# Attention: products with values four blocks behind the scores, six buffers of probabilities, and another order of the row units

## The chip, the cores and the metric

The kernel runs on one core of a Trainium2 chip. The metric is device microseconds (us) of the whole program. The engines are PE (TensorE: matrix products and transposes), DVE (VectorE), ACT (ScalarE), POOL (GpSimd) and SP (SyncE, which here issues every DMA).

## The reference, cut to what matters

A transformer block with causal attention and a soft mixture of experts. Input x has 8 batches of 1024 tokens of width 256; attention has 16 heads of 16.

```
qkv    = layernorm(x) @ W_packed + b_packed           # q, k, v: 8 x 16 heads x 1024 x 16
scores = q @ k.T / 4, masked causally
attn   = softmax(scores) @ v
x      = x + layernorm(attn @ W_out + b_out)
# then the mixture: logits = layernorm(x) . phi, softmax over the batches (dispatch) and over the
# slots (combine), slots @ W + b, combined; x + layernorm(of that)
```

The change touches the attention alone.

## The kernel before

The program runs in stages: `project_qkv`, `attend`, `close_attention`, `dispatch_and_experts`, `combine`. Only `attend` (L395) is changed. `project_qkv` has written q and k to DRAM as three bf16 parts each, and v.

`attend` works on *quads*: four heads of one batch, 32 quads in all, numbered q. Matrix products of a quad are of three kinds.

- **Row units** (`row_unit`, L712, product in L717) compute scores with queries on the partitions, only to find each query's maximum. A quad has 48 units, 4 heads times the pieces of 8 query tiles; a tile qt needs (qt+1)*128 keys, in pieces of at most 512. Each unit goes to one of four PSUM buffers `row_ps` (unit u to buffer u % 4). DVE reduces it (`reduce_unit`, L637: L643 for a piece without the diagonal, L648 with the mask) and releases the buffer through `row_used`.
- **Score blocks** (`scores`, L731, product in L738) compute scores again, transposed (keys on the partitions), with the maxima already subtracted: three extra rows of q, the *shift*, hold the negative maxima in bf16 parts. A quad has 12 blocks, here s0 to s11, in the order of `blocks` (L454): s0 to s7 for queries 512 to 1023, s8 to s11 for queries 0 to 511. They are 512, 512, 512, 512, 512, 384, 256, 128 and 512, 384, 256, 128 queries wide; each is four products (h = 0 to 3, one for each head) into a ring of three PSUM buffers `col_ps`, so that the product of h=3 waits for the exponential of h=0 of its own block. ACT takes the exponential (L608) into the block's buffer of `probs`. In blocks with the diagonal POOL sets what lies above it to zero (L593).
- **Products with values** (`pv`, L742, product in L757) multiply block k of `probs` with v into `o_ps`: here pv0 to pv11. After pv7 and after pv11 ACT copies `o_ps` out (`evacuate`, L611, copy in L616); pv8, and pv0 of the next quad, wait for that copy, since there is one `o_ps`. In ACT's own order the copy stands between two blocks of exponentials.

PE's order is written out by hand. One *body* (L761) per quad has 12 *steps* of `ORDER` (L467): a score block and the product with values that stands `PV_LAG` = 3 blocks behind it. So body q begins with s3 of quad q beside pv0, has s11 beside pv8 as its step 8 (steps count from 0), and then s0, s1, s2 of the next quad (written s0', s1', s2') beside pv9, pv10, pv11. Between the four products of a score block stand row units of quad q+2, as many as `paced_rows` (L474) gives, which spreads them by columns: 2, 4, 4, 3, 3, 5, 4, 2, 2, 6, 5, 8 units in steps 0 to 11. None stands beside a product with values. The first 30 bodies have row units, the last two none.

Units come in the order of query tiles 7, 6, 5 ... 0 (L442); in a tile of more than 512 keys four units of 512 columns come first and then four of the rest:

```
units += [(qt, h, 0, min(n, HALF)) for h in range(QUAD)]
if n > HALF:
    units += [(qt, h, HALF, n - HALF) for h in range(QUAD)]
```

The maxima of quad q+2, made in body q, are split into three bf16 parts by DVE at that body's end (`split_maxima`). In the next body PE transposes them right behind row unit `TURN_AT` = 12 (`turn`, L723) into the last 64 columns of that unit's PSUM buffer, so the unit has to be at most 448 wide: unit 12 is the first of 384. DVE reduces that unit and copies the turned shift to `shift_T` (L659), and SP issues a DMA of it (24 KB) into the extra rows of q (`load_shift`, L537). PE waits for that DMA ahead of s0' (L776).

SP's order in a body: the DMA of the result of the body before (L544), in some bodies one small transfer of denominators (L554, L558), then for quad q+3 twelve DMAs of 128 KB (L531) and one of 512 KB of values (`att_v`, L533), which wait until quad q-1 is wholly used (`probs_used` of the last buffer), and then `load_shift` (L539). All of them go out on one queue.

Of the kernel before, what the change touches and what calls it, by code (L numbers as in the profile page):

```python
# [36 lines left out]
class Place:  # L37
# [11 lines left out]
    def sb(self, name, shape, dt=F32):  # L49
        return self.stack.enter_context(self.nc.sbuf_tensor(f"{self.prefix}_{name}", shape, dt))  # L50
# [4 lines left out]
    def sem(self, name):  # L55
        s = self.stack.enter_context(self.nc.semaphore(f"{self.prefix}_{name}"))
        self.all_sems.append(s)
        return s

    def sems(self, name, n):  # L60
        return [self.sem(f"{name}{i}") for i in range(n)]
# [333 lines left out]
def attend(nc, parts_in, v_in, identb, mask, out_T, inverse_out):  # L395
# [5 lines left out]
    with Place(nc, "att") as place:  # L401
# [5 lines left out]
        NROW = 4  # L407
        masked_rows = [sb(f"masked_rows{i}", [P, HALF], BF16) for i in range(NROW)]
        gate = sb("gate", [1, 2])
        NPROB = 4  # L410
        probs = [sb(f"probs{i}", [P, QUAD, HALF]) for i in range(NPROB)]
        o_sb = sb("o_sb", [P, 2, HALF])
        den, inverse = sb("den", [P, P]), sb("inverse", [P, P])
        QT = S // P
# [15 lines left out]
        col_ready, col_used = sems("col_ready", NCOL), sems("col_used", NCOL)  # L430
        probs_masked, probs_used = sems("probs_masked", NPROB), sems("probs_used", NPROB)
        o_out = sem("o_out")
# [6 lines left out]


        units = []
        for qt in reversed(range(QT)):  # L442
            n = (qt + 1) * P
            units += [(qt, h, 0, min(n, HALF)) for h in range(QUAD)]
            if n > HALF:
                units += [(qt, h, HALF, n - HALF) for h in range(QUAD)]
        NU = len(units)
        RING = NU // NROW
        TURN_AT = 12
        TURNED = (slice(0, SHIFT_ROWS * QUAD * QT), slice(HALF - P // 2, HALF))  # L450
        assert NROW == QUAD and NU % NROW == 0 and TURN_AT % NROW == 0 and units[TURN_AT][3] <= HALF - P // 2

# [3 lines left out]
        COLS = NB * QUAD // NCOL  # L456
        BLKS = NB // NPROB

# [4 lines left out]

        PV_LAG = 3
        ORDER = [((0, k), k - PV_LAG) for k in range(PV_LAG, NB)] + [((1, k), NB - PV_LAG + k) for k in range(PV_LAG)]  # L467

        def block_columns(k):
            c, kt = blocks[k]  # L470
            first = max(0, kt * P - c * HALF)
            return c * HALF + first, first, HALF - first, kt * P >= c * HALF
# [15 lines left out]
        def masked_before(k):  # L488
            return sum(block_columns(j)[3] for j in range(k) if j % NPROB == k % NPROB)

        def gates_before(k):
            return sum(block_columns(j)[3] for j in range(k))

        GATES = gates_before(NB)
        MASKED = [masked_before(NB + i) for i in range(NPROB)]

        def use(q, u):
            return RING * q + u // NROW

        def turn_use(q):  # L500

            if isinstance(q, int) and q == B * NQUAD - 1:
                return use(q + 1, 0)
            return use(q + 1, TURN_AT)

# [8 lines left out]
        def ones_rows(g):  # L514

            return k_rows[g][SCORE_ROWS:P, :, :].rearrange("p h n -> p (h n)").bitcast(F32)

        place.start_sems()
        with nc.Block() as block:

            @block.sync
            def _(sp):
                def load(q, g, b, used=True):
                    tokens = bass.ds(b * S if isinstance(b, int) else sp.snap(b * S), S)

                    if used:
                        sp.wait_ge(probs_used[NPROB - 1], ONE + BLKS * (q - 3))
                    for rows, parts, base in ((q_rows[g], Q_PART, 0), (k_rows[g], K_PART, HEADS * HD)):
# [69 lines left out]
            def _(act):  # L598
                def exponentials(q, k):
                    _, first, width, diagonal = block_columns(k)  # L600
                    i = k % NPROB

                    act.wait_ge(probs_used[i], ONE + BLKS * q + k // NPROB)
                    for h in range(QUAD):
                        n = k * QUAD + h
                        slot = n % NCOL
                        act.wait_ge(col_ready[slot], ONE + COLS * q + n // NCOL + 1)
                        ins = act.activation(probs[i][:, h, 0:width], col_ps[slot][:, 0:width], ACT.Exp, scale=float(HD) ** -0.5)  # L608
                        ins.then_inc(col_used[slot], 1)
# [10 lines left out]
                for g in range(1, NQUAD):  # L620
                    act.activation(ones_rows(g), ones_rows(0), ACT.Copy).then_inc(ones_copied, 1)
                for k in range(PV_LAG):
                    exponentials(0, k)
# [12 lines left out]
            def _(dve):  # L636
                def reduce_unit(q, u, before):  # L637
# [6 lines left out]
                    else:  # L644
                        if not (isinstance(q, int) and q == 0 and u < NROW):
# [3 lines left out]
                                                       out if k0 else NEG, ALU.add, ALU.max, out)  # L649
                    if before is not None and u == TURN_AT:  # L650

# [59 lines left out]
            def _(pe):  # L711
                def row_unit(q, g, u):  # L712
# [5 lines left out]
                                    k_rows[g][0:SCORE_ROWS, h, k0:k0 + width], start=True, stop=True)  # L718
                    if u == TURN_AT and not (isinstance(q, int) and q == 0):
                        ins = turn(q - 1)  # L720
                    ins.then_inc(row_ready[slot], 1)

                def turn(q):  # L723
                    pe.wait_ge(shift_ready, ONE + q + 1)
                    return pe.transpose(row_ps[0][TURNED].bitcast(BF16), shift[:, :, :].rearrange("p a b -> p (a b)"), identb[:, :])
# [65 lines left out]
                pe.wait_ge(ones_copied, ONE + NQUAD - 1)  # L791
                for k in range(PV_LAG):
                    for h in range(QUAD):
# [819 lines left out]
def block_kernel(nc, x, w_packed, b_packed, w_out, b_out, phi, w_exp, b_exp, out):  # L1613
    B, S, E = x.shape
    scratch = lambda name, shape, dt=F32: nc.dram_tensor(name, shape, dt).ap()
    parts = scratch("parts", (3, 2 * E, B * S), BF16)
    v_ones = scratch("v_ones", (B, P, S // P, 2 * E))
    att_T = scratch("att_T", (B, 2 * E, S))
    x1 = scratch("x1", (B, S, E))
    inverse = scratch("inverse", (B, HEADS, S))  # L1620
    logits = scratch("logits", (B, S, phi.shape[1] * phi.shape[2]))
    y = scratch("y", (B, phi.shape[1] * phi.shape[2] // P, P, E))
    with Place(nc, "all") as place:
        ident = place.sb("ident", [P, P])
        identb = place.sb("identb", [P, P], BF16)
        with Place(nc, "mask") as m:
            mask = m.sb("mask", [P, P])
            load_constants(nc, place, ident, identb, mask)
            project_qkv(nc, x, w_packed, b_packed, ident, parts, v_ones)
            attend(nc, parts, v_ones, identb, mask, att_T, inverse)  # L1630
        row_max = place.sb("row_max", [P, S // P, B])
        with Place(nc, "moe") as moe:

            xfT_sb = moe.sb("xfT", [P, E // P, B * S])
            phi_sb = moe.sb("phi", [P, E // P, phi.shape[1] * phi.shape[2]])
            xf_sb = moe.sb("xf", [P, B * S // P, E])
            close_attention(nc, x, att_T, w_out, b_out, ident, inverse, x1, (xfT_sb, xf_sb, phi_sb), phi)
            dispatch_and_experts(nc, (xfT_sb, xf_sb, phi_sb, row_max), x, phi, w_exp, b_exp, ident, y, logits)
        combine(nc, logits, row_max, y, x1, ident, out)
# [21 lines left out]
```

## Time and profile before

| | |
|---|---|
| median of 3 runs | 2935.86 us (2934.59 to 2937.24) |
| profiled execution | 2931.5 us, span 2929.8 us from the first to the last instruction |
| TensorE clock, mean over the span | 0.964 of full speed |
| busy share of the span | PE 93%, DVE 78%, ACT 50%, POOL 26% |
| row units on PE (L717) | 1536 products, 428.6 us busy |
| score blocks on PE (L738) | 1536 products, 438.4 us busy |
| products with values on PE (L757) | 3072 instructions, 328.4 us busy |
| exponentials on ACT (L608) | 1536, 662.0 us busy |

Busy times of PE count a matrix product up to its modelled end, while the next one already streams: three products of 512 columns that follow each other show 0.81 us together and 0.22 us from start to start. So a wait on PE is read here from the starts of two rows and the columns between them (512 columns 0.215 us, 384 0.163, 256 0.11, 128 0.055).

### The profile page before, as it was taken

Reading aid. Unit: us, or ns where it says so; the run is one execution under the profiler, and the core shown is the slowest. Engines: PE = TensorE matmul, PEld = TensorE weight load, DVE = VectorE, ACT = ScalarE, POOL = GpSimd, SP = SyncE. Lnnn points to the kernel's source line nnn. Section 1 sums busy time; section 2 is a strip of 40 time slices with the busy share of each in tenths; the row PEclk is TensorE's granted clock in tenths of the full one; section 3 lists DMA queues with packets and bytes.
Section 4 is the critical chain, followed back from the end, with each engine's and each line's share of the span. In section 5 each row is a group of like instructions: output and inputs, shape, how many; then the busy total and the mean of one; then the engine's idle time right before and its main releaser. Section 6 shows DMA issues by size and latency. Waiting matters only on the chain. (4 is left out here: it accounts for less than half of the span.)

```text
span 2929.8 us, 51256 instructions
## 1 busy us (share of the span) xinstructions
PE 2716.0 (93%) x19008; PEld 1948.8 (67%) x19008; DVE 2286.1 (78%) x4927; ACT 1461.2 (50%) x2532; POOL 749.0 (26%) x850
## 2 busy tenths in 40 slices
PE   7978999999999998476999999999999986999998
PEld 4642333333333332255999999999999975999997
DVE  7978888988989884286888888888888854666664
ACT  4541777777777777254222223222222313666664
POOL 4540221212222121263223222322322220111111
PEclk9985999999999999798999999999999997999999
DMA  6876464655546460573434544444454435666663
GB/s 208 271 242 97 74 111 84 102 92 94 99 86 108 87 102 25 165 242 115 88 98 107 130 107 107 103 101 99 107 132 105 108 85 204 209 224 209 226 208 111
DMA packets 349745, 385.94 MB, mean 132 GB/s; under 512 B 18868, under 2 KB 299832, under 8 KB 339000
## 3 DMA queue, kind: packets, MB, share of 16 engines
q1 hardware_dynamic: 349496, 382.67, 50.8%
q8 instruction: 150, 2.46, 0.4%
q14 instruction: 99, 0.81, 0.1%
HBM read 221.91 MB, written 159.91 MB: 130 GB/s over the span
## 5 line engine op out<-in xcount | busy, mean ns | idle before, releaser
L608 ACT ACTIVATE att_probs<-att_col_ps 128x512 f32<-128x512 f32 (+3 forms) x1536 | 662.0, 496 | 264.7 <-PE att_col_ps L738 246.3
L1249 PE MATMUL disp_ring<-moe_phi,moe_xfT 128*128 128x128 f32 x4096 | 482.7, 277 | 9.7 <-ACT disp_kept L1216 7.1
L1237 POOL TENSOR_TENSOR disp_probs<-disp_probs,disp_inverse 128x1024 f32<-128x1024 f32 x128 | 301.4, 2355 | 736.7 <-DVE disp_inverse L1173 736.7
L1221 ACT ACTIVATE disp_probs<-disp_probs 128x1024 f32<-128x1024 f32 x128 | 135.3, 1057 | 699.9 <-DVE disp_probs L1157 699.9
L1262 PE MATMUL disp_slots_ps<-disp_probs,moe_xf 128*128 128x128 f32 x4096 | 478.3, 275 | 2.7 <-POOL disp_probs L1237 2.7
L1249 PEld LDWEIGHTS disp_ring<-moe_phi,moe_xfT 128*128 128x128 f32 x4096 | 471.7, 193 | 10.7 <-ACT disp_kept L1216 7.7
L1262 PEld LDWEIGHTS disp_slots_ps<-disp_probs,moe_xf 128*128 128x128 f32 x4096 | 469.9, 192 | 4.6 <-POOL disp_probs L1237 3.1
L717 PE MATMUL att_row_ps<-att_k,att_q 96*128 96x512 bf16 (+3 forms) x1536 | 428.6, 339 | 41.7 <-DMA att_k<-parts 25.0
L738 PE MATMUL att_col_ps<-att_q,att_k 99*128 99x512 bf16 (+3 forms) x1536 | 438.4, 332 | 18.3 <-ACT att_probs L608 17.7
L738 PEld LDWEIGHTS att_col_ps<-att_q,att_k 99*128 99x128 bf16 x1536 | 147.2, 97 | 383.1 <-issue 180.4
L1596 PE MATMUL comb_o_ps<-comb_y_both,comb_hi 128*128 128x512 f32 x1024 | 374.3, 404 | 11.2 <-DVE comb_lo L1527 11.2
L643 DVE TENSOR_REDUCE att_mx<-att_row_ps 128x1 f32<-128x512 f32 x512 | 322.8, 682 | 47.2 <-PE att_row_ps L717 46.7
L757 PE MATMUL att_o_ps<-att_probs,att_v 128*32 128x512 f32 (+3 forms) x3072 | 328.4, 500 | 0.0
L648 DVE CUSTOM_DVE_ANT_0 att_masked_rows<-att_row_ps,att_wide_mask,att_mx 128x256 bf16<-128x256 f32 (+3 forms) x512 | 257.4, 545 | 49.0 <-PE att_row_ps L717 44.6
L1598 PE MATMUL comb_o_ps<-comb_y_both,comb_lo 128*128 128x256 f32 x1024 | 287.3, 281 | 0.0
L717 PEld LDWEIGHTS att_row_ps<-att_k,att_q 96*128 96x128 bf16 x1536 | 146.7, 98 | 188.0 <-DVE att_mx L648 69.0
L1151 DVE TENSOR_REDUCE disp_batch_max<-disp_ring 128x128 f32<-128x1024 f32 x128 | 156.6, 1223 | 123.9 <-PE disp_ring L1249 123.9
L1527 DVE TENSOR_TENSOR comb_lo<-comb_turned,comb_hi 128x1024 fp32r<-128x1024 f32 x128 | 156.4, 1223 | 120.5 <-ACT comb_hi L1445 120.5
L1168 DVE TENSOR_REDUCE disp_total<-disp_probs 128x128 f32<-128x1024 f32 x128 | 247.7, 1935 | 0.8 <-issue 0.8
L592 POOL TENSOR_TENSOR att_gate<-att_gate 1x1 f32<-1x1 f32 x256 | 46.9, 183 | 776.1 <-ACT att_probs L608 776.1
L1596 PEld LDWEIGHTS comb_o_ps<-comb_y_both,comb_hi 128*128 128x128 f32 x1024 | 193.1, 189 | 49.6 <-DVE comb_lo L1527 11.5
L648 DVE CUSTOM_DVE_ANT_0 att_masked_rows<-att_row_ps,att_wide_mask 128x256 bf16<-128x256 f32 (+3 forms) x512 | 215.2, 486 | 8.8 <-PE att_row_ps L717 8.7
(116 smaller groups left out, 3422.5 us busy)
## 6 DMA issues: line engine op xcount, KB each, us to landing
logits<-disp_kept SPq DMA_DIRECT2D x128, 512.0 KB, 5.3
comb_rows<-logits SPq DMA_DIRECT2D x64, 1024.0 KB, 5.4
parts<-qkv_parts SPq DMA_DIRECT2D x64, 384.0 KB, 2.8
att_q<-parts SPq DMA_DIRECT2D x192, 128.0 KB, 5.1
att_k<-parts SPq DMA_DIRECT2D x192, 128.0 KB, 7.6
v_ones<-qkv_v_ones SPq DMA_DIRECT2D x16, 1024.0 KB, 5.7
att_v<-v_ones SPq DMA_DIRECT2D x32, 512.0 KB, 10.1
att_T<-att_o_sb SPq DMA_DIRECT2D x32, 512.0 KB, 3.1
```

Source lines behind the costliest of these rows:

```text
L608: ins = act.activation(probs[i][:, h, 0:width], col_ps[slot][:, 0:width], ACT.Exp, scale=float(HD) ** -0.5)
L643: ins = dve.tensor_reduce(out, row_ps[slot][:, 0:n], AX.X, ALU.max)
L648: ins = dve.tensor_tensor_reduce(masked_rows[slot][:, 0:n], row_ps[slot][:, 0:n], wide_mask[:, S - n:S], 1.0, out if k0 else NEG, ALU.add, ...
L717: ins = pe.matmul(row_ps[slot][:, 0:width], q_rows[g][0:SCORE_ROWS, h, qt * P:(qt + 1) * P], k_rows[g][0:SCORE_ROWS, h, k0:k0 + width], st ...
L738: pe.matmul(col_ps[slot][:, 0:width], k_rows[g][0:SCORE_ROWS + SHIFT_ROWS, h, kt * P:(kt + 1) * P], q_rows[g][0:SCORE_ROWS + SHIFT_ROWS, h ...
L757: ins = pe.matmul(o_ps[h * HPAD:(h + 1) * HPAD, first:HALF], v_ones[g][:, kt, h * HPAD:(h + 1) * HPAD], probs[i][:, h, 0:width], start=(kt ...
L1168: step.done(dve.tensor_reduce(total[:, :], buf(t).rearrange("p b n -> p n b"), AX.X, ALU.add))
L1237: pool.tensor_tensor(probs[t % NPROB][:, :, :], probs[t % NPROB][:, :, :], inverse[t % 2][:, :].unsqueeze(1).to_broadcast([P, B, P]), ALU. ...
L1249: ins = pe.matmul(ring[slot][:, b, :], xfT[:, e, b * S + t * P:b * S + (t + 1) * P], phi_sb[:, e, bass.ds(c * P, P)], start=(e == 0), stop ...
L1262: ins = pe.matmul(slots_ps[:, e, b, :], xf[:, b * MT + t, e * P:(e + 1) * P], probs[t % NPROB][:, b, :], start=(t == 0 and b * P % HALF == ...
L1596: pe.matmul(o_ps[t % 2][:, :], hi[s][:, c, :], y_both[k][:, at, :, :].rearrange("p i e -> p (i e)"), start=(at == 0), stop=(at == CHUNKS - ...
L1598: ins = pe.matmul(o_ps[t % 2][:, 0:E], lo[s][:, c, :], y_both[k][:, at, 0, :], start=False, stop=(at == CHUNKS - 1), skip_group_check=True)
```

## The change

Three things are changed, all in `attend`.

1. `NPROB` goes from 4 to 6: six buffers of `probs`, 8 KB of each partition for each. Block k uses buffer k % 6.
2. `PV_LAG` goes from 3 to 4. Body q now begins with s4 beside pv0 and has s11 beside pv7, s0' beside pv8, s1', s2', s3' beside pv9, pv10, pv11. Before body 0 stand four score blocks in place of three.
3. Row units begin with query tile 6 (896 keys: four units of 512 columns and four of 384), then tile 7 (1024 keys: eight units of 512), then 5 to 0 as before. `TURN_AT` goes from 12 to 4, which is the first unit of 384 in the new order.

By `paced_rows` the steps then have 2, 4, 4, 2, 4, 4, 4, 2, 3, 6, 5, 8 row units. From unit 16 on the units are the same as before.

```diff
-        NPROB = 4
+        NPROB = 6
...
-        for qt in reversed(range(QT)):
+        for qt in (QT - 2, QT - 1, *reversed(range(QT - 2))):
...
-        TURN_AT = 12
+        TURN_AT = 4
...
-        PV_LAG = 3
+        PV_LAG = 4
```

## Rows read from the trace of the kernel before

**Rows 1.** Busy times in a stretch: us, then each engine (instructions), PEclk, DMA share, GB/s.
```profile
272.00:1136.00 864.00, 841.25 (x5803) 298.75 (x5801) 763.96 (x2592) 653.51 (x1512) 183.55 (x480) 0.99 0.50 89
```
**Rows 2.** Timeline, PE: start us, us, engine, line, output<-inputs; first and last turn of 30.
```profile
289.48 0.22 PE L725 MATMUL att_row_ps<-all_identb,att_shift 128*96 128x128 bf16 x1
...
1116.09 0.22 PE L725 MATMUL att_row_ps<-all_identb,att_shift 128*96 128x128 bf16 x1
```
**Rows 3.** Timeline, PE, steps 6 to 9 of the body that began at 594.03.
```profile
609.00 0.56 PE L717 MATMUL att_row_ps<-att_k,att_q 96*128 96x256 bf16 x3
609.40 0.49 PE L738 MATMUL att_col_ps<-att_q,att_k 99*128 99x384 bf16 x2
...
611.33 0.55 PE L738 MATMUL att_col_ps<-att_q,att_k 99*128 99x256 bf16 x3
...
612.46 0.41 PE L738 MATMUL att_col_ps<-att_q,att_k 99*128 99x128 bf16 x2
612.70 0.22 PE L717 MATMUL att_row_ps<-att_k,att_q 96*128 96x128 bf16 x1
613.29 0.23 PE L738 MATMUL att_col_ps<-att_q,att_k 99*128 99x128 bf16 x1 [0.37 <-ACT att_probs L608]
613.45 1.06 PE L757 MATMUL att_o_ps<-att_probs,att_v 128*32 128x512 f32 x8
614.45 0.39 PE L738 MATMUL att_col_ps<-att_q,att_k 99*128 99x512 bf16 x1
```
**Rows 4.** Timeline, PE: step 0 of the same body, and its end.
```profile
594.91 0.38 PE L717 MATMUL att_row_ps<-att_k,att_q 96*128 96x512 bf16 x1
595.31 0.39 PE L738 MATMUL att_col_ps<-att_q,att_k 99*128 99x512 bf16 x1
...
622.18 0.43 PE L757 MATMUL att_o_ps<-att_probs,att_v 128*32 128x128 f32 x8
622.54 0.39 PE L738 MATMUL att_col_ps<-att_q,att_k 99*128 99x512 bf16 x1
```
**Rows 5.** Timeline, ACT, of the same body, and two PE rows that release it.
```profile
602.08 0.28 PE L738 MATMUL att_col_ps<-att_q,att_k 99*128 99x256 bf16 x1
602.46 1.42 ACT L608 ACTIVATE att_probs<-att_col_ps 128x256 f32<-128x256 f32 x4 [0.56 <-PE att_col_ps L738]
...
604.28 0.23 PE L738 MATMUL att_col_ps<-att_q,att_k 99*128 99x128 bf16 x1
604.61 0.28 ACT L608 ACTIVATE att_probs<-att_col_ps 128x128 f32<-128x128 f32 x1 [0.73 <-PE att_col_ps L738]
...
612.45 0.62 ACT L616 ACTIVATE att_o_sb<-att_o_ps 128x512 f32<-128x512 f32 x1
612.92 0.91 ACT L608 ACTIVATE att_probs<-att_col_ps 128x128 f32<-128x128 f32 x4
```
**Rows 6.** Timeline, SP, of the same body: the DMA of values and that of the shift.
```profile
601.75 0.65 SPq L533 DMA_DIRECT2D att_v<-v_ones  x1
604.60 0.75 SPq L539 DMA_DIRECT2D att_q<-att_shift_T  x1
```
**Rows 7.** The values' DMA, issue and landing, in the first and last of 28 bodies.
```profile
317.22 0.56 SPq L533 DMA_DIRECT2D att_v<-v_ones  x1
DMA to landing us min/median/max: 9.2/9.2/9.2
...
1086.77 0.56 SPq L533 DMA_DIRECT2D att_v<-v_ones  x1
DMA to landing us min/median/max: 8.5/8.5/8.5
```
**Rows 8.** Busy times while a shift's DMA of the first body runs by itself.
```profile
292.50:292.80 0.30, 0.30 (x6) 0.13 (x3) 0.30 (x2) 0.00 (x0) 0.30 (x2) 1.00 0.23 49
```
**Rows 9.** Timeline: ACT ahead of body 0, and PE at the end of the stage.
```profile
272.62 7.71 ACT L608 ACTIVATE att_probs<-att_col_ps 128x512 f32<-128x512 f32 x15 [55.61 <-PE att_col_ps L738]
...
1181.18 2.36 PE L757 MATMUL att_o_ps<-att_probs,att_v 128*32 128x512 f32 x32
```

## The prediction

> **What bounds the kernel now.** I read the busy times of the attention stage first, then PE's timeline of one body, then ACT's and SP's beside it. In the 864 us from the first score to the last row unit PE is busy 841, DVE 764 and ACT 654 [rows 1]: PE bounds the stage, DVE is 88% busy. The work is periodic: from the turn of body 0 to that of body 29 are 826.6 us, 28.50 for each body [rows 2], so one body read closely stands for 30.
>
> In that body (594.03 to 622.54, the start of the next s3 [rows 4]) I subtract from each distance of two starts the columns that stream between them. A switch to and from a product with values costs some 0.25 us in all 12 steps; it stays. What is left are waits on ACT and on DVE. The reader is to see in [rows 3]: 0.08 us at 609.00 (three row units of 256 need 0.33 and take 0.40), some 0.06 between 611.33 and 612.46, then 0.13 and 0.53 ahead of 613.29, where the last product of s11 waits for an exponential (0.37 of it is in the view's bracket). That is 0.80 us. The cause of the largest is in ACT's rows: the copy of `o_ps` starts at 612.45, the exponentials of s11 only at 612.92 [rows 5], and three short products of s11 give PE nothing to do until then. Step 0 has the same copy ahead of a wide block: there the wait is 0.40 - 0.21 = 0.19 us, from 594.91 to 595.31 [rows 4]. From 614.45 to 622.54, steps 9 to 11, are 8.09 us [rows 3, 4], in part waits for row buffers that DVE still holds.
>
> **The change, part by part.**
>
> *Lag of four.* No product goes or comes; steps 0 to 8 hold s0' in place of s3 (both 512 wide), the same pv0 to pv8, and by the front's counts the same 29 units. So only waits can differ. Steps 9 to 11 have the same widths on both sides and the same units, so they keep 8.09 us. New step 8 is s0' behind the copy of pv7, with row units behind its products 0, 2 and 3: for its first two units what step 0 is now, s4 behind the copy of pv11. I give it step 0's wait, 0.19. New step 6 (s10 beside pv6): product 3 is ready after 3 x 0.11 + 4 x 0.11 = 0.77 us and needs the exponential of product 0, which starts 0.38 behind it [rows 5], takes about 0.43 (four take 1.42) and is seen 0.09 later: 0.90, a wait of 0.13. New step 7 (s11 beside pv7): ready after 3 x 0.055 + 2 x 0.215 = 0.60, needed 0.33 + 0.28 [rows 5] + 0.09 = 0.70: a wait of 0.10. Sum 0.42 for 0.80: **0.38 us less in each body, 11.4 us in 30**. Bounds: nothing saved, if ACT is as late as now; all 0.80 gone, 24 us.
>
> *The first blocks and the last.* Ahead of body 0 stand four more exponentials of 512 columns, where 15 take 7.71 us [rows 9]: 4 x 0.51 = 2.1 us more, with no row unit beside them. In the last quad the same 2.1 us are missing, but there pv8 has to wait for a copy, 0.62 [rows 5], that now comes behind s11, and for its release, by estimate 0.5 with the rest of pv7, between products that follow each other without a gap today (2.36 us [rows 9]). I take 1.0 back: **1.1 us more**. Bounds 0 and 2.
>
> *Six buffers.* Block k would need pv of block k-6 done, today k-4; PE's order has done it before in both, so no exponential waits and nothing is gained. Reload of quad q+3 still waits for all of quad q-1. 0; were the two buffers what lets the lag of four run at all, they are its price, 16 KB of each partition.
>
> *Order of row units and the turn.* Each quad has the same units. DVE meets eight masked units of 512 and 384 in another order, its sum is the same. Turn and DVE's copy move from step 3 to step 1; the unit that carries the turn reuses the buffer of unit 0, reduced behind `split_maxima`, so the shift is there when PE comes. 0 on PE and DVE. Queued behind the turn on PE is all the rest; if it waited, everything would. A body has one turn and one copy before and after, so below and above 0 stand only waits of row buffers; I price them in the third rival.
>
> *The shift's DMA.* Here the order matters. SP can now issue it as soon as the loads of quad q+3 are out: right behind the values' DMA, at 602.4, not 604.6 [rows 6], no earlier, since SP issues in order. But s0' now starts earlier too. Without a wait, step 9 begins at 20.42 - 0.38 = 20.04 us into the body, and step 8, which takes 6 x 0.215 + 0.055 + 0.19 + 0.1 + 1.0 and small gaps = 2.70, at 17.34; today s0' begins at 20.42. The loads begin where they did, and the values' DMA in front lands at 611.95 = 17.9 us into the body (issue plus 10.2 us for this one). In 28 bodies with loads I added each landing to its issue (first and last: 317.22 + 9.2 is 17.43 into body 1, 1086.77 + 8.5 is 16.67 into body 28 [rows 7]): 16.2 to 18.4, mean 17.5. When the shift itself lands the trace does not say; it was never waited for, so before 20.4. Its own 24 KB take 0.5 us at 49 GB/s [rows 8], on a small part of the engines. From both sides: half a us ahead of the values' landing, when its engines finish their share early, or with it. A PE that waits starts step 8 at landing + 0.07, and loses less of the copy's wait later (it then needs 2.55 to step 9): the body is max(28.12, landing + 0.07 + 10.64). Summed over the 28 bodies what exceeds 28.12 is 1.6 us with the shift 0.5 us before the values, 4.7 with 0.2 before, 8 with it together. I take the middle: **4.7 us**. Further out, 0.5 us behind the values, 15 us.
>
> Beside this row a rule of the Trainium skill (page "DMA: Bandwidth & Descriptors", section "Queues, rings and completion order") speaks against moving the issue: a DMA from SP is split over at most 16 rings, each ring is consumed in order, and the completion lands only after earlier writes of that engine. By it an earlier issue behind the same loads brings nothing, and with engines that finish apart the shift may land before or behind the values; by the rule alone the sum keeps its ends, and no row here shows the shift's landing.
>
> *Sum.* -11.4 + 1.1 + 4.7 = -5.6. The profiled execution, 2931.5 us (span 2929.8 and 1.7 around it), becomes 2925.9; the median of the runs lies 4.4 above the profiled one, so I forecast **2930.3 us** for it.
>
> **Rivals.**
>
> *The shift is always in time.* If its few engines finish their part of the values early, the 4.7 falls away: -10.3, 2925.6. For it: 24 KB only, on few engines. Against it: 2 MB in front of it on the same queue, and landings near 17.5 against a need at 17.34.
>
> *The shift's DMA becomes the bound, and the kernel slower.* Place: PE's wait ahead of s0' in step 8, with all later products behind it and DVE running dry. It decides from the point where landing + 10.71 exceeds 28.50, that is 17.79 on the mean, 0.3 behind the values' mean landing. If the shift comes 0.7 us behind the values (its own 0.5 and a late receipt), the sum over bodies is 23 us: -10.3 + 23 = 13 more, 2949. For it: in order behind the loads. Against it: the share that it needs is small, and its receipt need not await engines on which it has no part.
>
> *DVE takes what PE gives.* The waits turn up as waits for row buffers in steps 4 to 6, where four masked 512s now stand in front of four unmasked ones and the 256s: 2935.9 + 1.1 = 2937. For it: DVE 88% busy. Against it: 3 us free in each body.
>
> **How the numbers follow.** Forecast (2926 to 2936) 0.50; shift in time 0.22; DVE 0.15; shift late 0.13. A change under 0.2% (5.9 us) can't be told from none: faster is below 2930.0, slower above 2941.7. Of the forecast's 0.50 lie 0.22 below 2930.0 and 0.28 above; with the shift in time faster has 0.44. Slower are three quarters of the last case, 0.10; the rest, 0.46, is no difference. The range holds the shift in time with 4 us for the estimates of waits, and some of the late case: 2921 to 2942.
>
> **What would show it.** Turns 28.1 to 28.4 us apart, not 28.50. Ahead of the last product of s11 a wait of about 0.1 us, no longer 0.5; ahead of that of s0' about 0.2. Right or wrong on the shift: waits of s0' for DMA `att_q<-att_shift_T`, none before, in some 15 of 28 bodies, 5 us together. A PE that idles on DVE in steps 4 to 6, turns further apart than 28.50, or no DMA wait at all, would each prove a term wrong.

## The result, and the profile after

| | before | after |
|---|---|---|
| median of 6 runs each | 2935.61 us (2932.97 to 2937.24) | 2947.98 us (2945.62 to 2958.82) |
| ratio, 95% interval | | 1.0048 [1.0032, 1.0064] |
| profiled execution, span | 2931.5, 2929.8 us | 2946.14, 2944.4 us |
| mean clock of the span | 0.964 | 0.963 |

The kernel became 12.4 us slower. The forecast was 2930.3 us and the range ended at 2942; the time is that of the rival that I gave 0.13, the shift's DMA as the bound (2949).

All of it is in the attention stage. Its last copy of `o_ps` began at 1183.61 us before and at 1200.55 after, 16.9 later; from there to the end the program took 2.3 us less, a stretch in which nothing was changed. Three views of the kernel after answer to [rows 1 to 3]. First the busy times of the stage, in the columns of [rows 1], and the first and last turn from PE's timeline:

```profile
272.00:1150.00 878.00, 839.10 (x5773) 296.38 (x5774) 760.60 (x2570) 655.84 (x1507) 183.38 (x480) 0.99 0.50 87
```
```profile
285.65 0.22 PE L725 MATMUL att_row_ps<-all_identb,att_shift 128*96 128x128 bf16 x1
...
1130.15 0.22 PE L725 MATMUL att_row_ps<-all_identb,att_shift 128*96 128x128 bf16 x1
```

PE, DVE and ACT have as much to do as before in a stage that is 14 us longer: what came is idle time. The turns are (1130.15 - 285.65) / 29 = 29.12 us apart, where they were 28.50 [rows 2]. The view of waits names it (what waited, for what: us in total, times, longest):

```profile
PE att_col_ps L738 <- DMA att_q<-att_shift_T: 27.9, 26, 2.1
...
PE att_col_ps L738 <- ACT att_probs L608: 6.6, 20, 0.6
```

The first line is new: 26 of 28 bodies wait for the shift, 1.07 us on the mean. The second is what the lag was to remove, and it removed most of it. The same group before:

```profile
PE att_col_ps L738 <- ACT att_probs L608: 17.7, 50, 0.6
```

So both movements that the prediction spoke of are there; the larger one was mis-sized.

One body shows how the wait comes about. This is body 16 after, which began at 746.60: SP's issues of the values and of the shift, the time to landing of the values, and PE's rows from the end of step 7 into step 8.

```profile
753.76 0.71 SPq L533 DMA_DIRECT2D att_v<-v_ones  x1
754.52 0.77 SPq L539 DMA_DIRECT2D att_q<-att_shift_T  x1
DMA to landing us min/median/max: 11.0/11.0/11.0
```
```profile
763.57 0.43 PE L757 MATMUL att_o_ps<-att_probs,att_v 128*32 128x128 f32 x8
765.53 0.39 PE L738 MATMUL att_col_ps<-att_q,att_k 99*128 99x512 bf16 x1 [1.54 <-DMA att_q<-att_shift_T]
...
767.65 1.94 PE L757 MATMUL att_o_ps<-att_probs,att_v 128*32 128x512 f32 x8
```

The shift was issued 8 us into the body, 9.5 us before PE was through with step 7, and that helped nothing: the values in front of it landed at 753.76 + 11.0 = 764.76, and PE was released at 765.53, 0.77 later. Over the 26 waiting bodies the release came 0.73 us behind the values' landing on the mean (-0.28 to 1.27). The last row holds a second cost, told at the end: these eight instructions take 1.06 us in other bodies, here 1.94.

What the DMA engines do in these microseconds is in the busy times (columns of [rows 1]; the last two are the DMA engines' share and GB/s):

```profile
763.50:764.20 0.70, 0.49 (x10) 0.16 (x8) 0.70 (x2) 0.65 (x4) 0.27 (x2) 1.00 0.58 127
764.20:764.75 0.55, 0.00 (x0) 0.00 (x0) 0.41 (x1) 0.46 (x1) 0.55 (x2) 1.00 0.00 0
764.75:765.50 0.75, 0.00 (x0) 0.00 (x0) 0.00 (x0) 0.00 (x0) 0.17 (x1) 1.00 0.00 0
```

From 764.20 on nothing is transferred any more. The values count as landed 0.55 us later and the shift 1.3 us later: PE waits for the completion of a transfer whose data has already gone.

### The profile page after: what moved, and what is told of

Its sections match the earlier page's. It is cut to its first block and busy times, and to the rows that moved or that the text cites. A ratio compares the mean times of both kernels' runs of the same rounds, so it can differ in the third digit from the quotient of the medians.

```text
span 2944.4 us, 51260 instructions
## 1 busy us (share of the span) xinstructions
PE 2714.6 (92%) x19008; PEld 1947.9 (66%) x19008; DVE 2285.3 (78%) x4927; ACT 1466.2 (50%) x2532; POOL 747.5 (25%) x850
## 5 line engine op out<-in xcount | busy, mean ns | idle before, releaser
L738 PE MATMUL att_col_ps<-att_q,att_k 99*128 99x512 bf16 (+3 forms) x1536 | 437.0, 333 | 35.2 <-DMA att_q<-att_shift_T 27.9
```

Source lines behind the costliest of these rows:

```text
L738: pe.matmul(col_ps[slot][:, 0:width], k_rows[g][0:SCORE_ROWS + SHIFT_ROWS, h, kt * P:(kt + 1) * P], q_rows[g][0:SCORE_ROWS + SHIFT_ROWS, h ...
```

## The experiments

### Which part: the lag, or the order of the units?

**The shift's DMA ahead of the loads.** The change is kept whole; SP only issues the shift before the loads of quad q+3.

```diff
+                    if not (b == B - 1 and g == NQUAD - 1):
+                        load_shift(q + 1, (g + 1) % NQUAD)
                     if three:
                         load(q + 3, (g + 3) % NQUAD, b + (g + 3) // NQUAD)
-                    if not (b == B - 1 and g == NQUAD - 1):
-                        load_shift(q + 1, (g + 1) % NQUAD)
```

> The changed kernel with one thing moved: SP issues the shift's DMA ahead of the thirteen loads of a body instead of behind them (the loads then go out some 4 us later). Theory A (the lag itself pays, and what costs is that the shift's DMA completes behind the loads in front of it on SP's queue): no wait of s0' for the shift, turns 28.06 us apart as in the first bodies of the changed kernel, 0.44 us less than before in each of 30 bodies and 1 to 2 us more at the ends: 2923 to 2925 us. Rival B (the shift's own DMA is slow to complete, wherever it stands): waits stay, 2940 or more. Rival C (loads that go out later come too late for the next body): no wait for the shift but waits of row units for DMA, 2935 or more.

2919.44 us, median of 6 runs (2916.77 to 2925.46), beside 2934.61 for the kernel before: ratio 0.9948 [0.9934, 0.9963]. No product waits for the shift. This kernel is better than both. From its timeline of PE, the turns, and steps 7 and 8 of one body:

```profile
286.05 0.22 PE L725 MATMUL att_row_ps<-all_identb,att_shift 128*96 128x128 bf16 x1
...
636.16 0.33 PE L738 MATMUL att_col_ps<-att_q,att_k 99*128 99x128 bf16 x2
636.42 0.42 PE L757 MATMUL att_o_ps<-att_probs,att_v 128*32 128x128 f32 x8
636.77 0.39 PE L738 MATMUL att_col_ps<-att_q,att_k 99*128 99x512 bf16 x1
...
637.65 0.38 PE L717 MATMUL att_row_ps<-att_k,att_q 96*128 96x512 bf16 x1
638.05 0.39 PE L738 MATMUL att_col_ps<-att_q,att_k 99*128 99x512 bf16 x1
638.28 0.22 PE L717 MATMUL att_row_ps<-att_k,att_q 96*128 96x128 bf16 x1
638.43 1.07 PE L757 MATMUL att_o_ps<-att_probs,att_v 128*32 128x512 f32 x8
...
1099.87 0.22 PE L725 MATMUL att_row_ps<-all_identb,att_shift 128*96 128x128 bf16 x1
```

The turns are 813.82 / 29 = 28.06 us apart, 0.44 less than before. s0' follows pv7 at once (636.42 to 636.77), and before its last product PE waits 638.05 - 637.65 - 0.215 = 0.19 us for the exponential of product 0: the wait that the prediction carried over from step 0. The 0.53 ahead of the last product of s11 [rows 3] is 0.05 now. So the lag has a real gain; in the kernel after the wait for the shift takes it back and more, and the last turn stands at 1130.15 in place of 1099.87.

**The order of the units alone**, on the kernel before: query tile 6 first and `TURN_AT` 4, with four buffers and a lag of three.

```diff
-        for qt in reversed(range(QT)):
+        for qt in (QT - 2, QT - 1, *reversed(range(QT - 2))):
...
-        TURN_AT = 12
+        TURN_AT = 4
```

> The kernel before with the third part of the change alone: row units begin with the 896-key tile and the turn comes at unit 4; lag of three and four buffers as before. Theory A: nothing, 2934 to 2937, turns 28.50 apart, since s0' still begins at 20.4 us and the shift lands by 18.5. Rival (the new order of the row units makes PE wait for row buffers): turns further apart, 2940 or more.

2938.26 us (12 runs), ratio 1.0007 [0.9998, 1.0016]: no difference that the times show. No wait for the shift. The turns are 28.62 apart, 0.12 more than before, 3.6 us in 30 bodies, in small waits of PE for row buffers (0.07 and 0.06 us in the body that I read). The shift was issued earlier here too, and this brought nothing.

**The lag alone**, on the kernel before: six buffers and a lag of four, the old order and the turn at unit 12.

```diff
-        NPROB = 4
+        NPROB = 6
...
-        PV_LAG = 3
+        PV_LAG = 4
```

> The kernel before with the lag of four and six buffers alone; the order of the row units and the turn at unit 12 stay, so the shift's DMA is issued some 2 to 3 us later than in the changed kernel. Theory A (its landing is set by the loads in front, not by its issue): the same waits as in the changed kernel, 2945 to 2950. Rival (the issue sets the landing): 2 us more of wait in each of 28 bodies, 2990 or more.

2952.35 us (6 runs), ratio 1.0056 [1.0042, 1.0071]. Its row of the waits:

```profile
PE att_col_ps L738 <- DMA att_q<-att_shift_T: 23.7, 24, 1.9
```

Here SP issues the shift 11.3 us into the body, 2 to 3.6 us later than in the kernel after, and PE waits much the same (23.7 us in all, 27.9 there). By the updates of its semaphore in the kept traces the shift lands 18.3 us into the body on the mean in both kernels. So behind the loads the time of its issue does not set when it lands. A body without a wait takes 28.16 here and 28.06 with the new order: with a lag of four the order of the units gains 0.10, with a lag of three it lost 0.12. Both are under what times of the whole kernel can tell, and why the sign differs stays open.

### Why it is late: the queue's order, few engines, or the issue?

**The shift's DMA in three**, one for each of the three extra rows, so that more DMA engines carry it: in the kept traces the landing of the whole shift is three updates of its semaphore, that of each piece sixteen. The waits count three DMAs for one; all else is as after.

```diff
-                    sp.dma_start(q_rows[g][SCORE_ROWS:SCORE_ROWS + SHIFT_ROWS, :, :],
-                                 shift_T[:, :]).then_inc(shift_loaded[g], 16)
+                    for r in range(SHIFT_ROWS):
+                        sp.dma_start(q_rows[g][SCORE_ROWS + r:SCORE_ROWS + r + 1, :, :].rearrange("r h (c n) -> r (h c) n", n=P),
+                                     shift_T[r * QUAD * QT:(r + 1) * QUAD * QT, :]).then_inc(shift_loaded[g], 16)
```

> The changed kernel with the shift's DMA in three, one for each row of the shift, so that each can be spread over 16 DMA engines instead of 3; its place behind the loads stays. If the 0.75 us that the shift lands behind the values on the mean are its own time on few engines, the waits fall to about a third, 10 us in all, and the time to 2928 to 2932. If the shift just completes behind the loads however it is spread, the time stays at 2945 to 2949; three issues and three completions could make it 1 or 2 us more.

2963.82 us (5 runs), ratio 1.0113 [1.0094, 1.0133], the slowest of all. The wait grew:

```profile
PE att_col_ps L739 <- DMA att_q<-att_shift_T: 34.0, 26, 2.1
```

The last of the three lands 0.7 us behind the values on the mean, as late as the one did. So the time is not that of 24 KB on few engines, and the theory of few engines falls. Between the turns of bodies 0 and 29 PE's granted clock was at half for 8 stretches where the kernel after has 3, which is some of the further loss.

**The shift's DMA between the keys and the values**, otherwise as after.

```diff
                 def load(q, g, b, used=True, shift=False):
...
+                    if shift:
+                        load_shift(q - 2, (g - 2) % NQUAD)
...
-                        load(q + 3, (g + 3) % NQUAD, b + (g + 3) // NQUAD)
-                    if not (b == B - 1 and g == NQUAD - 1):
+                        load(q + 3, (g + 3) % NQUAD, b + (g + 3) // NQUAD, shift=True)
+                    elif not (b == B - 1 and g == NQUAD - 1):
```

> The changed kernel with the shift's DMA issued between the twelve loads of q and k and the 512 KB of values, so that only 1.5 MB stand in front of it. Theory A (each load in front costs it time on the one queue): the values take 1.8 us (512 KB at 290 GB/s), the shift lands that much earlier, near 16.4 us against a need at 17.4: waits in a few late bodies only, turns 28.06 to 28.2 apart, 2919 to 2924. Rival B (it completes when the whole stretch of transfers ends, whatever its place in it): waits as in the changed kernel, 2944 or more.

2919.9 us (6 runs), ratio 0.9949 [0.9937, 0.9962], as with the shift ahead of everything. One wait is left of 26:

```profile
PE att_col_ps L740 <- DMA att_q<-att_shift_T: 0.5, 1, 0.5
```

With twelve loads of 128 KB in front of it the shift is in time; with the 512 KB of values as well it is not. It is the transfers in front that set the landing. The margin is thin: by its semaphore the shift lands 16.6 us into the body on the mean, 1.7 earlier than in the kernel after, and s0' needs it at 17.33. No run shows the 290 GB/s of the expectation: from 750.00 to 764.20 in body 16 of the kernel after the engines moved 146 GB/s. What the runs show is that the values in front cost the shift 1.7 us, for the 1.8 expected.

**The shift's DMA on ACT's queue**, issued by ACT behind the exponentials of s6, 6.4 us into the body; the row is ACT's issue in one body.

```diff
-                    if not (b == B - 1 and g == NQUAD - 1):
-                        load_shift(q + 1, (g + 1) % NQUAD)
...
+                        if kv == 2 and not (b == B - 1 and g == NQUAD - 1):
+                            act.wait_ge(row_used[0], ONE + turn_use(q + 1) + 1)
+                            act.dma_start(q_rows[(g + 1) % NQUAD][SCORE_ROWS:SCORE_ROWS + SHIFT_ROWS, :, :],
+                                          shift_T[:, :]).then_inc(shift_loaded[(g + 1) % NQUAD], 16)
```
```profile
596.69 0.76 ACTq L630 DMA_DIRECT2D att_q<-att_shift_T  x1
```

> The changed kernel with the shift's DMA issued by ACT on its own queue, behind the exponentials of s6 at about 7 us into the body; SP issues the loads alone, as early as in the changed kernel. Theory A (it is the order on SP's queue that holds the shift back): it lands within some 3 to 5 us, no wait, 28.06 to 28.2 us from turn to turn (ACT has room for the issue in that step), 2919 to 2925. Rival D (the DMA engines are full until the loads end, and a second queue has to wait as well): waits of 0.5 us or more in most bodies, 2935 to 2948.

2925.73 us (6 runs), ratio 0.9959 [0.9945, 0.9973]; no product of s0' waits for the shift in the view of the waits. But theory A is right on the wait alone and not on the landing. By the updates of its semaphore the shift takes 9.0 us from issue to landing on the mean (5.6 to 11.0), not 3 to 5, where it takes 3.0 with nothing in front, as shown below. It lands 15.4 us into the body on the mean, at the latest at 17.38, with s0' due at 17.33. So the loads on SP's queue hold it up on a second queue as well, as rival D has it, though not to their end: it lands 2.7 us ahead of the values. It was also issued 2.1 us earlier than in the kernel after, and no run separates that from the other queue. The attention ends as early here as with the shift first (last copy begun at 1170.47 and 1171.46); the longer time comes from the rest of the program, which nothing here touches and which took 8.3 us more in the profiled execution.

### Was it late before, unseen?

**POOL waits for the shift, before the change.** In the kernel before nobody waits for the shift, and no view of the profile prints a landing for its DMA. Here POOL, which has nothing urgent there, waits for it ahead of the mask of block 9. Only the wait is added.

```diff
+                        if k == 9 and not (b == B - 1 and g == NQUAD - 1):
+                            pool.wait_ge(shift_loaded[(g + 1) % NQUAD], ONE + 16 * (b + (g + 1) // NQUAD + 1))
```

> The kernel before with one wait more, to make the shift's landing visible: POOL waits for the shift's DMA ahead of its mask of block 9, which is not needed until pv9, 4 us later. Theory A (the shift always landed about 0.7 us behind the values, which the trace of before could not show): POOL is released by the DMA at 17 to 19 us into a body, on the mean near 18.2, 0.5 to 1.0 behind the values' landing; time as before. Rival E (it was only the earlier issue in the changed kernel, right behind the values, that made it late): released at 17.3 or with the values, so that POOL hardly waits.

2937.01 us in one run, beside 2935.61, and the turns are 28.50 apart as before: the wait disturbs nothing. One body, which began at 593.31: SP's issues, the values' landing, and POOL's release.

```profile
600.92 0.76 SPq L533 DMA_DIRECT2D att_v<-v_ones  x1
...
603.87 0.76 SPq L539 DMA_DIRECT2D att_q<-att_shift_T  x1
DMA to landing us min/median/max: 10.6/10.6/10.6
```
```profile
612.79 0.18 POOL L594 TENSOR_TENSOR att_gate<-att_gate 1x1 f32<-1x1 f32 x1 [3.64 <-DMA att_q<-att_shift_T]
```

The values land at 611.52, 18.21 us into the body, and POOL is released at 19.48. In the 23 of 28 bodies in which POOL waited, the release came 17.5 to 19.6 us into the body, 18.3 on the mean, and 0.70 behind the values (-0.33 to 1.27); in the other five the shift was there before POOL came. So the shift was always this late; s0' began at 20.4 and did not see it. The kept trace of the kernel before says the same with no wait added: by the updates of its semaphore the shift landed 17.0 to 19.3 us into the body, 18.2 on the mean, and 0.66 behind the values (-0.17 to 1.23).

**POOL waits for a shift that goes first**, on the kernel with the shift ahead of the loads, ahead of block 5's mask (`k == 5` in the same two lines).

> The kernel with the shift's DMA ahead of the loads, and POOL waits for it ahead of its mask of block 5, which pv5 needs only 7 us later. It shows the shift's own time from issue (5.2 us into a body) to landing with nothing in front of it. If the DMA is quick by itself, as the 2.2 us of the 64 KB of denominators say, POOL is released at 7.3 to 7.8 us. If its 3 engines and its completion make it slow by themselves, at 8 to 9 us, and part of what it lands behind the values is its own.

2921.01 us in one run. In one body:

```profile
595.66 0.75 SPq L539 DMA_DIRECT2D att_q<-att_shift_T  x1
...
598.90 0.18 POOL L594 TENSOR_TENSOR att_gate<-att_gate 1x1 f32<-1x1 f32 x1 [4.80 <-DMA att_q<-att_shift_T]
```

598.90 - 595.66 = 3.2 us from issue to release; over 27 bodies 2.8 to 3.2. With nothing in front the shift lands 8.0 to 8.4 us into the body, 10 us before it does behind the loads. The packets and the semaphore in the kept trace divide these 3.0 us on the mean: 1.4 from the start of the issue to the first packet, 0.5 for the packets, 1.1 from the last packet to the landing.

### Can more be had?

**The order alone, with the shift first**, at a lag of three: the edits of the second experiment and of the first together.

> The kernel before (lag of three, four buffers) with the new order of row units, the turn at unit 4 and the shift's DMA ahead of the loads. Theory A: with a lag of three nothing waited for the shift, so its earlier landing brings nothing: 28.62 us from turn to turn as with the order alone, 2936 to 2940. Rival (loads that are spread differently, or the earlier shift, are what made the kernel with the shift first faster): 2925 or less.

2939.2 us (12 runs), ratio 1.0011 [1.0001, 1.0020]; turns 28.62 apart, as without the shift's move. An earlier landing has no worth of its own: it pays only where the lag has moved s0' in front of it.

**Row units paced by DVE's time**, on the kernel with the shift first: `paced_rows` spreads the units by what DVE needs for each in place of their columns, and 3% ahead.

```diff
-            columns = [width + 32 for _, _, _, width in units]
+            columns = [605 if k0 + width < (qt + 1) * P else (145 if k0 else 80) + 1.03 * width for qt, _, k0, width in units]
-            out = [sum(1 for n in range(NU) if sum(columns[:n]) + columns[n] / 2 <= sum(columns) * m / at) for m in marks]
+            out = [sum(1 for n in range(NU) if sum(columns[:n]) + columns[n] / 2 <= sum(columns) * m / at * 1.03) for m in marks]
```

> The kernel with the shift's DMA ahead of the loads, and row units paced by DVE's time for each kind of unit in place of columns, and 3% ahead, so that four masked 128-column units stand ahead of pv8 and not in a bunch behind it. What is left of waits in a body are 0.63 and 0.69 us, both for row buffers behind narrow units, because DVE idles some 1.0 us during pv8. If DVE's idle time is what they come from: 0.5 to 1.0 us less in each body, 27.1 to 27.6 from turn to turn, 2890 to 2905. If DVE or ACT is the bound by then (DVE works some 25.5 us of a body): 2915 to 2920, waits in other places.

2920.16 us (5 runs), ratio 0.9946 [0.9933, 0.9959]; turns 28.00 apart, 0.06 less, where 0.5 to 1.0 was expected. A miss: other waits took the place of those for row buffers. PE's waits of score products for exponentials rose from 6.3 us in 19 waits with the shift first to 13.8 in 48. One of them, in step 0 of a body, ahead of the last product of s4:

```profile
646.85 0.39 PE L738 MATMUL att_col_ps<-att_q,att_k 99*128 99x512 bf16 x1 [0.26 <-ACT att_probs L608]
```

## Why the prediction was wrong, point by point

- **Lag of four: right.** Predicted 0.38 us less in each body, measured 28.50 - 28.06 = 0.44 with the new order of the units, and 28.50 - 28.16 = 0.34 with the old one. The waits of the steps named were 0.19 for 0.19 predicted (s0'), 0.05 for 0.10 (s11), 0.06 for 0.13 (s10).
- **First blocks and last: right.** With the shift first, PE's first score block is 7.82 us ahead of body 0 (272.77 to 280.59), where it was 5.86 (271.91 to 277.77): 2.0 more, 2.1 predicted. From the start of body 30 to the start of the last copy are 45.34 us (1126.12 to 1171.46), where they were 46.46 (1137.15 to 1183.61): 1.1 less, 1.0 predicted.
- **Order of units and turn: 0 predicted,** 0.12 more at a lag of three, 0.10 less at four. No weight in the sum. That the turn's earlier issue brings nothing behind the same loads was argued and is now shown: an issue 2 to 3 us later left the wait much as it was.
- **DVE takes what PE gives: did not happen.** Without the wait for the shift the turns are 28.06 apart, and PE's waits for row buffers don't hold the bodies to 28.50.
- **The shift's DMA: the step that failed.** The term was 4.7 us, with the shift landing 0.2 us ahead of the values and the bounds from 0.5 ahead to together with them (1.6 and 8). It lands 0.7 behind them, beyond both, and 26 bodies wait where some 15 were forecast. Against the kernel with the shift first, the wait costs 30.7 us between the first and the last turn, and 29.1 at the end of the attention (1200.55 for 1171.46). The mechanism and the formula were right: the shift lands 18.3 us into the body on the mean, past the decision point of 17.79 that the third rival named, and its sum at 0.7 us behind (23 us of waits) gives 13 us more, where 12.4 were measured. (For 0.5 us behind, the same landings give 18 us by that formula, not the 15 of the prediction.) The agreement is closer than the terms: of the 30.7, 4.4 are the clock, below, which no term held, and the 26.3 that are left stand against 23; the lag's extra 0.06 in each body (1.8 us) and the 2.3 by which the rest of the program was shorter go the other way.
- **Why I sized it so.** No view printed the landing, and I wrote that the trace does not say it. The kept trace does, in the updates of the DMA's semaphore: these 28 landings of the kernel before, in the prediction's own formula, give 22 us of waits in 24 bodies in place of 4.7. Without them I took "its own 24 KB need 0.5 us on a small part of the engines" to mean that it could land before the values. That was the price of the data alone. The isolated shift needs 3.0 us from issue to release, most of which is not data. Behind the loads the 0.7 is not data either: in the kernel after, by the packets in the kept trace, the shift's last packet ends within 0.1 us of the values' last on the mean, but the shift lands 1.39 us behind its last packet and the values 0.64 behind theirs. Why the shift's completion takes the longer stays open; the spread DMA did not shorten it. The row of landings that I had (values: 17.5 on the mean, [rows 7]) against a need at 17.34 should have made the late case the likelier one, since in-order behind the values makes landing *with* them the early end and not the late one.

The rule of the Trainium skill that the prediction weighed (page "DMA: Bandwidth & Descriptors", section "Queues, rings and completion order": rings are consumed in order, and a completion lands only after the earlier writes of its engine) agrees with what was measured: an issue 2 to 3 us earlier on the same queue moved nothing, a place before the values moved it, and in one body of the kernel after the shift was ahead of the values, by 0.3 us, as a DMA on part of the engines may be.

## What to carry to other kernels

A wait that the trace does not show is not a landing in time by far: moving a consumer earlier uncovers every landing that happened to be just before it, so make such a landing visible first, from the updates of the DMA's semaphore if the trace has them or with a wait of an idle engine, and price the move from that number. The small urgent transfer behind the large loads on one queue landed just behind them here, whenever it was issued behind them and however it was cut. A place in front of them made it land 3.0 us after its issue; a second queue beside them removed the wait too, but with 9.0 us from issue to landing, and in the latest body without any margin. A gain that turns into a loss can be got back: here one pair of lines moved in SP's order makes 12 us slower into 15 us faster.

## What the runs showed of the hardware that was not expected

In 3 of the 26 waits for the shift (bodies 4, 16 and 21, waits of 1.77, 1.54 and 1.73 us) PE's granted clock fell to 0.50, the lower of its two levels (1.2 GHz), and stayed there for 3 to 4 us. Busy times around the wait of body 16, in the columns of [rows 1]:

```profile
764.60:765.60 1.00, 0.07 (x1) 0.07 (x2) 0.01 (x1) 0.06 (x1) 0.32 (x1) 1.00 0.00 0
765.60:766.60 1.00, 1.00 (x5) 0.34 (x5) 0.42 (x1) 0.58 (x2) 0.00 (x0) 0.83 0.00 0
766.60:767.60 1.00, 1.00 (x4) 0.25 (x2) 0.65 (x2) 1.00 (x3) 0.00 (x0) 0.50 0.00 0
...
768.60:769.60 1.00, 1.00 (x9) 0.09 (x2) 0.00 (x0) 0.00 (x0) 0.00 (x0) 0.50 0.00 0
769.60:770.60 1.00, 0.87 (x6) 0.37 (x7) 0.54 (x3) 0.54 (x1) 0.00 (x0) 0.96 0.00 0
```

PE is idle in the first microsecond, the clock falls only when it is at work again, and it is back at 0.96 in the last row. These three bodies were 31.17, 31.07 and 31.29 us long where others with like waits take 29.7: 4.4 us in all. Body 2, with a wait of 2.06 us, kept the full clock, so the length of the wait alone does not decide it; what does stays open.

The other surprise is how long a small transfer takes by itself: 2.8 to 3.2 us for 24 KB from issue to the release of the engine that waits, where the data occupies its engines for 0.5 us by the rate of [rows 8].
